# Gathers by tile into a ring, one-hot matrices that carry the coefficients, and a relational layer that gathers x

### Which function is being tuned?

```python
# second layer: one matrix for each of 8 relations, mean over each (relation, target)
deg = segment_sum(1, edge_type * n + dst); norm = 1 / max(deg, 1)[edge_type * n + dst]
msg = (x @ weight[r])[edge_type, src] * norm[:, None]
out = segment_sum(msg, dst) + x @ self_weight + bias

# fourth layer: two attention layers of 8 heads x 64, then one of 1 head x 128
h = (x @ W).reshape(n, heads, -1)
e = leaky_relu(al_src[src] + al_dst[dst], 0.2)
ex = exp(e - segment_max(e, dst)[dst])
alpha = ex / segment_sum(ex, dst)[dst]
out = segment_sum(h[src] * alpha[:, :, None], dst)
```

### What does the change do?

The gathers go by tile: 782 tiles of 128 edges a pass, in a ring of 16 row slots, each freed when the last visit of its tile is summed. A visit is now a pair of one tile and one window of 32 targets, 896 in a pass, four to a batch. The rows themselves are no longer multiplied: for attention, VectorE puts the coefficients of the 8 heads into a matrix of 8 x 32 columns, and TensorE multiplies two halves of it (4 heads x 32 targets each) with the two halves of the row; a column of ones in each head of 65 columns gives the denominator. Of each product only the blocks whose heads agree are used. Sums stay in PSUM until a window ends; ScalarE then copies them out and clears the banks. The targets of the visits are loaded from HBM, on all partitions, to make the turned one-hot matrix without a transpose.

The relational pass gathers rows of x itself, sums them for each (relation, target) with a one-hot matrix over 8 x 32 columns, and stores those sums to HBM. A new phase, `finish`, loads them back by blocks of 128 targets, divides by the counts (GpSimd), turns them and multiplies them by the 8 matrices; the dense phases `rel` and `self` are gone. The set-up makes its lists for tiles and windows of 32 in a new way, in single VectorE steps.

```diff
-B = 4
-GROUP = B * P
-GROUPS = -(-E // GROUP)
-V = GROUPS + WINDOWS - 1
 UNROLL = 4
 LONG_TURN = 12
-AHEAD = 3
 TILES = -(-E // P)
+DW = 32
+PER_BLOCK = P // DW
+PW = WINDOWS * PER_BLOCK
+BATCH = 4
+ROW_SLOTS = 16
+V = -(-(TILES + PW) // ROW_SLOTS) * ROW_SLOTS
+NB = V // BATCH
+T_CHUNKS = -(-TILES // P)
+LANDED = 5
+MCOLS = 8 * DW
...
-PHASES = [("conv", "gcn1"), ("conv", "gcn2"), ("dense", "rel"), ("dense", "self"), ("pass", "norm"), ("conv", "mean"),
+PHASES = [("conv", "gcn1"), ("conv", "gcn2"), ("pass", "rel"), ("finish", "rel"), ("conv", "mean"),
           ("dense", "h1"), ("pass", "att8"), ("dense", "h2"), ("pass", "att8"), ("dense", "h3"), ("blocks", "att1")]
...
-        rows_g = arena[:, 13520:17744].rearrange("p (s b c) -> p s b c", s=2, b=B)
-        rows_w = arena[:, 17744:21904].rearrange("p (s b c) -> p s b c", s=2, b=B)
-        onehot = arena[:, 21904:23952].rearrange("p (u b c) -> p u b c", u=UNROLL, b=B)
-        onehot_t = sb("onehot_t", [P, 2, B, P], BF16)
-        index_now = sb("index_now", [P, UNROLL, B], I32)
...
+        rows_g = arena[:, 13520:13520 + ROW_SLOTS * ROW].rearrange("p (s c) -> p s c", c=ROW)
+        weights = arena[:, 22096:22096 + 2 * BATCH * MCOLS].rearrange("p (s b c) -> p s b c", s=2, b=BATCH)
+        onehot_t = arena[:, 24144:24144 + BATCH * P].bitcast(BF16).rearrange("p (s c) -> p s c", s=2)
+        targets_f = arena[:, 24656:24656 + 2 * BATCH * P].bitcast(F16).rearrange("p (s c) -> p s c", s=4)
...
+        rows_x = arena[:, 0:ROW_SLOTS * (D + 1)].rearrange("p (s c) -> p s c", c=D + 1)
+        sums_out = arena[:, 2100:2100 + 4 * (D + 1)].rearrange("p (s c) -> p s c", s=2)
+        sums_in = arena[:, 3000:3000 + 3 * PER_BLOCK * 2 * (D + 1)].rearrange("p (s w c) -> p s w c", s=3, c=D + 1)
...
+            def store_rows(q):
+                sp.wait_ge(sem("conv_done"), chunk_of("gcn2", q) + 1)
+                ws = chunk_windows(q)
+                sp.dma_start(x_table[ws[0] * P:(ws[-1] + 1) * P, :].rearrange("(w p) c -> p w c", p=P), x_cur[:, ws[0]:ws[-1] + 1, :]
+                             ).then_inc(sem("x_rows_stored"), 16)
...
+                    def store_sums(w, s, turn):
+                        sp.wait_ge(sem("window_out"), out_at + w + 1)
+                        sp.dma_start(rel_sums[bass.ds(w, 1), :, :].rearrange("w p c -> p (w c)"), sums_out[:, s, :]).then_inc(sem(f"sums_stored{s}"), 16)
...
+                    def load_targets(i, u):
+                        if later(i, 1):
+                            sp.wait_ge(sem("onehot_turned"), turned + i * 4 + u - 3)
+                        sp.dma_start(targets_f[:, u, :], visit_rows.rearrange("(b v) e -> b (v e)", v=BATCH)[bass.ds(i * 4 + u, 1), :]
+                                     .rearrange("b e -> (b e)").partition_broadcast(P)).then_inc(sem(f"targets_loaded{u}"), 16)
...
-                def gather(n, k):
-                    s = k % 2
-                    if later(n, 2):
-
-                        if what == "att8":
-                            pool.wait_ge(sem("half_weighted"), half + n - 1)
-                        else:
-                            pool.wait_ge(sem("sum_ready"), summed + n - 1)
-                    pool.wait_ge(sem("index_staged"), staged + n + 1)
-                    pool.sem_inc(sem("gather_turn"), 1)
-                    for b in range(B):
-                        if b == B // 2 and what == "att8" and later(n, 2):
-
-                            pool.wait_ge(sem("rows_used"), used + n - 1)
-                            pool.sem_inc(sem("gather_turn"), 1)
-                        pool.indirect_dma_start(rows_g[:, s, b, 0:cols], None, table,
-                                                bass.IndirectOffsetOnAxis(ap=index_now[:, k, b:b + 1], axis=0)
-                                                ).then_inc(sem(f"gathered{s * B + b}"), 16)
-
-                loop_visits(pool, lambda: None, gather, lambda: None, steps=LONG_TURN)
+                summed = before(phase, "sum_ready")
+                landed = {k: before(phase, f"gathered{k}") for k in range(ROW_SLOTS)}
+
+                for t in range(TILES + LANDED):
+                    if t < TILES:
+                        if t >= ROW_SLOTS:
+
+                            end = pool.value_load(tile_end[0:1, t - ROW_SLOTS:t - ROW_SLOTS + 1], min_val=1, max_val=V)
+                            pool.wait_ge(sem("sum_ready"), end + summed if summed else end)
+                            pool.sem_inc(sem("slot_freed"), 1)
+                        pool.indirect_dma_start(slots[:, t % ROW_SLOTS, :], None, table,
+                                                bass.IndirectOffsetOnAxis(ap=tile_src[:, t:t + 1], axis=0)
+                                                ).then_inc(sem(f"gathered{t % ROW_SLOTS}"), 16)
+                    if t >= LANDED:
+                        k = (t - LANDED) % ROW_SLOTS
+                        pool.wait_ge(sem(f"gathered{k}"), landed[k] + ((t - LANDED) // ROW_SLOTS + 1) * 16)
+                        pool.sem_inc(sem("rows_ready"), 1)
+                pool.sem_inc(sem("rows_ready"), ROW_SLOTS)
...
+                    def evict(j, q):
+                        s, w = q % 2, j * PER_BLOCK + q
+                        end = act.value_load(window_end[0:1, bass.ds(w, 1)], min_val=1, max_val=V)
+                        act.wait_ge(sem("sum_ready"), end + summed if summed else end)
+                        if what == "rel":
+                            if q >= 2 or later(j, 1):
+                                act.wait_ge(sem(f"sums_stored{s}"), (j * 2 + q // 2) * 16)
+                            for x in range(2):
+                                last = act.activation(sums_out[:, s, x * cols:(x + 1) * cols], banks[:, 2 * s + x, 0:cols], ACT.Copy)
+                        else:
+                            for h in range(HEADS):
+                                k = h % 4
+                                last = act.activation(wide[q * DW:(q + 1) * DW, bass.ds(j, 1), h * HEAD:(h + 1) * HEAD],
+                                                      banks[k * DW:(k + 1) * DW, 2 * s + h // 4:2 * s + h // 4 + 1, k * HEAD:(k + 1) * HEAD], ACT.Copy)
+                        last.then_inc(sem("window_out"), 1)
+                        act.wait_ge(sem("window_out"), out_at + w + 1)
+                        for x in range(2):
+                            last = act.activation(banks[:, 2 * s + x, 0:cols], x_cur[:, 0:4, :].rearrange("p w c -> p (w c)")[:, 0:cols], ACT.Copy, scale=0.0)
+                        last.then_inc(sem("sums_free"), 1)
...
-                    def sum_rows(n, k):
-
-                        s = k % 2
-                        pe.wait_ge(sem("half_weighted" if what == "att8" else "weighted"),
-                                   at["half_weighted" if what == "att8" else "weighted"] + n + 1)
-                        if later(n, 2):
-
-                            pe.wait_ge(sem("sum_added"), at["sum_added"] + n - 1)
-                        for b in range(B):
-                            if what == "norm":
-                                pe.wait_ge(sem(f"gathered{s * B + b}"), at["gathered"] + (n - s) * 8 + 16)
-                            if b == B // 2 and what == "att8":
-                                pe.wait_ge(sem("weighted"), at["weighted"] + n + 1)
-                            if b == B - 1 and what == "att8":
-                                pe.wait_ge(sem("last_weighted"), at["last_weighted"] + n + 1)
-                            flags = {"start": b == 0, "stop": b == B - 1}
-                            hot = onehot[:, k, b, :]
-                            if what == "att8":
-                                pe.matmul(ps_sum[:, s, 0:HALF], hot, rows_w[:, s, b, 0:HALF], **flags)
-                                last = pe.matmul(ps_tail[:, s, 0:HALF], hot, rows_w[:, s, b, HALF:2 * HALF], **flags)
-                            else:
-                                last = pe.matmul(ps_sum[:, s, 0:D], hot, rows_g[:, s, b, 0:D], **flags)
-                        last.then_inc(sem("sum_ready"), 1)
...
+                    def look_up(i, u):
+                        b = i * 4 + u
+                        s = u % 2
+                        found = windows_of(pe, b)
+                        if u >= 2 or later(i, 1):
+
+                            pe.wait_ge(sem("joined"), at["joined"] + b - 1)
+                        pe.wait_ge(sem("onehot_turned"), at["onehot_turned"] + b + 1)
+                        for k in range(BATCH):
+                            block_of = nc.s_assert_within(pe.snap(found[k] >> (PER_BLOCK.bit_length() - 1)), 0, WINDOWS - 1,
+                                                          skip_runtime_bounds_check_because="a window's block")
+                            last = pe.matmul(banks[:, 4 + s, k * 6 * HEADS:(k + 1) * 6 * HEADS], onehot_t[:, s, k * P:(k + 1) * P],
+                                             values[:, bass.ds(block_of, 1), :], start=True, stop=True)
```

(178 more changed lines are left out.)

643 lines of the change are left out of this document (340 added, 303 removed).

### What did one profiled run look like?

One profiled execution on the slowest core, in us unless ns is written; L12 is line 12 of the kernel. 1 busy time (PEld: TensorE's weight loads), 2 busy tenths in 40 slices (PEclk: granted clock), 3 DMA queues, 4 the chain that ended last, 5 costly groups with the idle time before them and its releaser, 6 DMA issues.

```text
span 5704.7 us, 102124 instructions
## 1 busy us (share of the span) xinstructions
PE 4276.7 (75%) x22444; PEld 3294.4 (58%) x22445; DVE 3864.6 (68%) x12325; ACT 2202.1 (39%) x7087; POOL 2774.4 (49%) x2704
## 2 busy tenths in 40 slices
PE   6555559987777777596888888875788888885688
PEld 3321118845555555484666666664666666664687
DVE  8979991235555555446777777774577777777698
ACT  8703550031111111034454545442455545553554
POOL 0000000027777777302777777760577777774343
PEclk9979999975555555597999999997899999998899
DMA  1001237621121111344777777760577777774233
GB/s 57 1 9 66 102 137 293 265 112 52 52 52 52 52 52 52 132 180 133 201 202 201 202 199 201 200 188 33 162 203 202 202 200 202 201 201 121 87 131 106
DMA packets 253089, 784.21 MB, mean 137 GB/s; under 512 B 59353, under 2 KB 99205, under 8 KB 240207
## 3 DMA queue, kind: packets, MB, share of 16 engines
q0 software_dynamic: 168960, 533.63, 34.2%
q1 hardware_dynamic: 84047, 249.50, 11.8%
HBM read 712.56 MB, written 70.38 MB: 137 GB/s over the span
## 4 chain that ended last, share of the span: by engine, by line
POOL 32%; issue 31%; PE 16%; DVE 13%; ACT 4%; DMA 3%; DVEq 1%; POOLq 0%; ACTq 0%; SPq 0%
POOL arena L603 32%; PE banks L931 7%; PE banks L1115 2%; DVE arena L1322 2%; PE banks L908 2%; DVE arena L1150 1%; DVE arena L1535 1%; DVE arena L1319 1%; DVE arena L1538 1%; DVE x_cur L1367 1%; ACT arena L652 1%; ACT arena L657 1%; PE banks L1009 1%; PE banks L847 1%; PE banks L1102 1%
## 5 line engine op out<-in xcount | busy, mean ns | idle before, releaser
L603 POOL DMA_INDIRECT arena<-att_table,index_now x1760 | 1763.8, 1002 | 630.8 <-issue 598.9
L603 POOL DMA_INDIRECT arena<-rel_table,index_now x880 | 838.9, 953 | 1498.5 <-DVEq L1565 1230.6
L1074 PE MATMUL banks<-arena 128*128 128x260 f32 x3520 | 1113.6, 398 | 445.4 <-DVE arena L1619 445.4
L759 ACT ACTIVATE arena<-arena 128x64 f32<-128x64 f32 x3520 | 888.5, 335 | 1044.2 <-DVE arena L1614 1044.2
L1075 PE MATMUL banks<-arena 128*128 128x260 f32 x3520 | 1067.4, 385 | 0.0
L1074 PEld LDWEIGHTS banks<-arena 128*128 128x128 f32 x3520 | 638.8, 191 | 626.6 <-DVE arena L1619 407.4
L1619 DVE TENSOR_TENSOR arena<-arena 128x512 f32<-128x512 f32 x1320 | 836.2, 688 | 15.0
L780 ACT ACTIVATE onehot_t<-banks 128x512 bf16<-128x512 f32 x666 | 397.8, 597 | 1121.2 <-PE banks L1039 994.4
L1077 PE MATMUL banks<-arena 128*128 128x128 f32 x1760 | 644.2, 477 | 228.1 <-DMA arena<-rel_table,index_now 225.7
L1075 PEld LDWEIGHTS banks<-arena 128*128 128x128 f32 x3520 | 674.8, 192 | 105.6
L1077 PEld LDWEIGHTS banks<-arena 128*128 128x128 f32 x1760 | 446.6, 318 | 406.9 <-DMA arena<-rel_table,index_now 405.5
(11 more groups left out here) (262 smaller groups left out, 5397.3 us busy)
## 6 DMA issues: line engine op xcount, KB each, us to landing
arena<-c_matrix SPq DMA_DIRECT2D x36, 3200.0 KB, 10.6
arena<-c_matrix SPq DMA_DIRECT2D x28, 1600.0 KB, 6.9
c_matrix<-arena SPq DMA_DIRECT2D x200, 200.0 KB, 1.9
arena<-att_table,index_now POOLq DMA_INDIRECT x1760, 3.8
arena<-rel_table,index_now POOLq DMA_INDIRECT x880, 2.5
rel_table<-arena SPq DMA_DIRECT2D x26, 512.0 KB, 2.6
att_table<-arena SPq DMA_DIRECT2D x52, 256.0 KB, 2.0
arena<-target_rows SPq DMA_DIRECT2D x50, 64.0 KB, 2.9
```

What stands on the lines that cost most here:

```text
L603: pool.indirect_dma_start(rows_g[:, s, b, 0:cols], None, table, bass.IndirectOffsetOnAxis(ap=index_now[:, k, b:b + 1], axis=0)).then_inc(s ...
L759: last = act.activation(rows_w[:, s, b, h * HID:(h + 1) * HID], rows_g[:, s, b, h * HID:(h + 1) * HID], ACT.Copy, scale=rows_w[:, s, b, HC ...
L1074: pe.matmul(ps_sum[:, s, 0:HALF], hot, rows_w[:, s, b, 0:HALF], **flags)
```

### How long did it take before?

| what | before |
|---|---|
| time, median of 3 runs (lowest, highest) | 5712.02 us (5706.05, 5714.56) |
| the profiled execution: its time, its span | 5706.5 us, 5704.7 us |
| TensorE (matmul) busy | 4276.7 us, 75% |
| VectorE busy | 3864.6 us, 68% |
| ScalarE busy | 2202.1 us, 39% |
| GpSimd busy | 2774.4 us, 49% |
| chain that ended last, by engine | GpSimd 32%, issue 31%, TensorE 16%, VectorE 13% |
| first gather of the three passes, at | 1239.7, 2654.9 and 4036.7 us |
| mean granted TensorE clock | 0.864 |

### Faster or slower?

The edit cost 30.9% of the run time.

The changed kernel takes 7475.99 us (median of four runs, 7474.07 to 7480.15) where the kernel before took 5709.63 us beside it: 1.3094 times as long, with a 95% interval of 1.3071 to 1.3117.

| stretch, from the two traces | before, us | after, us | difference, us |
|---|---|---|---|
| start to the first relational gather | 1239.7 | 1190.8 | -49 |
| relational pass, first gather to last sum | 1111 | 1371 | +260 |
| last relational sum to the third layer's first matmul | 42 | 116 | +74 |
| first attention pass, first gather to last sum | 1193 | 1922 | +729 |
| second attention pass | 1189 | 1927 | +738 |

A forecast was written before the change was run, and what follows sets the result against it. GpSimd's gathers were to bound the edge passes. Terms of -130 (relational), -410 (attention), -85 (dense products), +135 (finishing) and +45 (setup) gave -445 us; with 85 us given back, 5350 us was predicted, range 5170 to 5640.

The forecast's parts named there:

- The gathers set the pace, and 782 of them at 1.25 us take 978 us: Edge passes: GpSimd's gathers pace each pass, 782 instead of 880, at 1.25 us each making 978 us.
- Neither should take over, but both gain register arithmetic: Edge passes: VectorE and TensorE were to stay behind GpSimd's gathers despite added register arithmetic, 3.3 against 4.4 us on VectorE.
- The 85 us given back for register work: Between all gathers: register loads, waits and increments were allowed 85 us, taken off the summed gain of 445 us.
- the slower case at 0.12: Gathers: register work not hidden, 0.3 us for each of 2346 gathers, 704 us more, about 5970 us; slower had chance 0.12.
- VectorE at 3.3 us for four visits: VectorE: four one-hot products of 0.4 us and the 0.348 us join, about 3.3 us against 4.4 us of gathers.
- The small terms: Outside the gathers: larger list setup +45 us, dense products -85 us, finishing stage less absorbed layer norm +135 us.

### Why was the prediction wrong?

The kernel came out 1766 us slower, and the main cause is the instruction time of TensorE's sequencer (the part of the engine under which the profile lists its register instructions, semaphore waits and increments). Every sum matmul now takes its row slot and its PSUM bank from registers, and every look-up its block, and the sequencer works these out between the matmuls: some 15,200 instructions of its own in an attention pass instead of some 2,000, about 0.1 us each, 1.39 us for the sums of a visit and, with the look-ups, over 8 us for a batch of four. With fixed operands for TensorE in the passes, and the same matmuls and waits, the kernel took 5676.78 us instead of 7475.99, and the relational pass 997 us instead of 1371. With a quarter of the matmuls' columns and all registers kept it took 7464.15 us. With two increments more per visit on that sequencer, which nothing waits for, it took 8285.10 us, 0.30 us more for each of 2688 visits. With the look-ups alone freed of their registers it took 6557.27 us, about 2.05 us less in each batch of the attention passes.

- **The gathers set the pace, and 782 of them at 1.25 us take 978 us.** This held for the gathers: in the changed kernel they still follow each other by 1.25 us where nothing holds them, and with fixed operands on TensorE those of the relational pass took 978.8 us from the first start (1186.8) to the last (2165.6). It failed as a statement of what bounds the passes: GpSimd waits 1843 us for TensorE in the attention passes.
- **The failing step: "Neither should take over, but both gain register arithmetic".** This was said of VectorE and TensorE, and it left the pace to GpSimd. The arithmetic was named and not priced. The diff gave the count (two packed-word loads, four slots, eight banks, four blocks and four wait values in a batch), and the trace of before had the price: TensorE's loads of a packed word took 302 ns there too, its register instructions 36 ns with the next 97 ns after their start. In an attention pass some 15,200 of them at about 0.1 us fill most of 1922 us. The relational pass was forecast 130 us shorter and came out 260 us longer; the two attention passes were forecast 410 us shorter together and came out 1467 us longer.
- **The 85 us given back for register work, and the slower case at 0.12.** The slower case (5970 us, were register work to cost 0.3 us for each gather) was the right kind of cost on the wrong engine, so that it allowed for a slower kernel was luck. On GpSimd the added load, wait and increments hid beside the 0.95 us of the gather before; the gap stayed 0.30 us. On TensorE two added increments cost their full 0.30 us a visit.
- **VectorE at 3.3 us for four visits.** This held for the work and failed for the same unpriced kind of cost. Once TensorE was freed, VectorE's instructions of one batch added up to 3.3 us (the four one-hot products took 1.68 us together, 1.6 forecast), but it repeated every 5.3 us: nearly all of the other 2 us are the waits ahead of the four factor products, three of 0.45 us and one of 0.63 us. With that limit the two attention passes took 1213 and 1218 us, 20 and 28 us more than in the kernel before. With the slot registers of those products gone as well, the kernel took 5366.35 us and an attention pass 1063 us.
- **The small terms.** The count stage of the set-up began 29 us later (45 estimated), the dense products estimated at 85 us came to 78 by the difference, and the finishing stage cost 74 us more than what it replaced (135 forecast). That the kernel without the register work took 5366 us, near the 5350 forecast, is in part luck: an attention pass then lost about 130 us, not 205, and the 85 us given back and the cheaper finishing stage made up for most of that.

The profile hides that the array is not the limit. The chain of waits puts 62% of the first attention pass down to the sum matmuls, yet streaming a quarter of their columns changed the time by 0.2%. In the first attention pass of the changed kernel a sum's matmul instruction follows the one before it by 0.43 us where the granted clock is 0.5 and by 0.22 us where it is 1.0, so that the array looks busy while it only keeps step with its sequencer. The Trainium skill, "Perfetto Trace Analysis", section "Identifying the Most-Contended Engine", says that matmul busy time does not measure how near TensorE is to its limit; the runs here agree, at 1191 us busy of 1923 with a quarter of the columns.

What stays open is how much of the gain a version that keeps the layer's sums could reach. The runs with fixed operands leave out which row is summed where, and the last also the rows' own coefficients; they show only the limits that come next: VectorE's register work at 5677 us, the gathers at 5366 us.

### What carries over to other kernels?

Before an operand or a wait is made to depend on a register, count the sequencer's instructions that it costs in one turn of the loop, at about 0.1 us each and 0.36 us for a load on this engine, and hold the sum against the turn's budget as one would for an engine. The kernel before had some 2,000 such instructions on TensorE in an attention pass; here many small matmuls, each with its own slot and bank, came to some 15,200 and were paced by their addresses. Where an engine shows "issue" ahead of its instructions and all others wait for it, look at its sequencer before its array.

### What did the runs show of the hardware?

TensorE's sequencer takes far longer for a register instruction than its record says: 36 ns recorded, 97 ns to the next; 51 and 151 ns for an increment. The Trainium skill, "Perfetto Trace Analysis", section "Sequencer-only Instruction (DRAIN, etc)", says that such a record covers the execution alone, and not the fetch or the waits around it; the trace agrees, with 61 ns beside each 36.

The sequencer did not slow down with the array. The mean granted clock was 0.83 (between 2.4 GHz and 1.2 GHz) in the first attention pass of the changed kernel and 0.50 (1.2 GHz) with a quarter of the columns, and the pass took 1924.0 and 1922.8 us. The Trainium skill, "Advanced Engine Details and Errata", section "Clock Domains", says that the sequencer of TensorE is not behind the gate that sets the array's clock; the two passes agree.

GpSimd's sequencer hid a load, a wait and two increments beside each indirect gather: the gap between two gathers was 0.30 us with them and without. TensorE's hid nothing beside its matmuls in these passes, and two more increments for each of 2688 visits cost 809 us, 0.15 us for each increment.
